# A macaron block with routed experts: when gathers may begin, where routing steps stand in the queues, and pieces of one cut

## The chip, the cores and the metric

The program runs on one core of a Trainium2 chip. A core has five engines that matter here, each with its own queue of instructions worked off in order: TensorE (PE, matmuls; its weight loads are listed as PEld), VectorE (DVE), ScalarE (ACT), GpSimd (POOL) and SyncE (SP, which only issues transfers). Engines wait for each other by semaphores. The metric is the time of one execution on the device in microseconds (us), median of several runs; lower is better.

## The reference

The block works on `x` of 2 x 2048 tokens with 256 features, in three steps:

```python
x = x + 0.5 * ffn(layernorm(x))
x = x + attn(layernorm(x), W_in, b_in, conv_w, conv_b, A, Bp, Cp, Dp, W_out, b_out)
x = x + 0.5 * ffn(layernorm(x))          # the same weights as in the first step

def ffn(x):                               # x: [4096, 256]
    shared_out = swiglu(x, shared_gate, shared_up, shared_down)      # 512 hidden features
    logits = x @ gate_w.T                                            # 8 experts
    top_id, score = argmax(logits), sigmoid(max(logits))
    # routed_out: every token goes through the swiglu of its one expert, scaled by score
    return shared_out + routed_out

def attn(x, ...):
    u = depthwise_conv4(x @ W_in + b_in) + conv_b                    # 512 features
    h_t = tanh(A) @ h_(t-1) + u_t * Bp ;  y_t = Cp @ h_t + Dp * u_t  # state of 16
    return silu(y) @ W_out + b_out
```

## The kernel before, in words

The 4096 tokens are 8 groups (`g`) of 512, or 32 tiles of 128 rows. They stay in SBUF in `acc`. A matmul of fp32 values is made of three (`mm3`, L422 to L424): each operand is split into a high part and a low part. ACT writes the high part (`hT_hi`, `xT_hi`, L879), DVE the low one by a subtraction (L1204; in the attention POOL does one of these, L1821). The queues of all engines are written out by hand; nothing is moved by a scheduler.

**An FFN layer** (L = 0 first, L = 1 last) has three parts on PE: the shared expert for one half of the groups, then the routed slots, then the shared expert for the other half. For routing, DVE scales each normed row by its score (`scale_rows`, L1456, four instructions for a group, k = 0 to 7 in the order `ORDER[L]`), and POOL scatters the rows, one indirect DMA for a tile, to `xs` in DRAM (`scatter`, L1845), sorted by expert. Each expert's rows begin at a new slot of 128 rows, so there are 39 slots, of which as many hold rows as the routing makes. `slot_experts` on DVE (L1291 to L1294) works out which expert each slot has. SP loads a slot (L2042), PE runs it through its expert, SP stores the result to `ys` (L2046). Slot s uses buffer j = s mod 3, and its store counts up the semaphore `s_yst[j]` by 16. The weights of an expert come by two DMAs from POOL (`wr_raw`, `wr_hi`) and POOL subtracts them for the low part `wr_lo`; for the first expert of a layer this cut is made in 3 pieces between scatters (L1877), for the others in one (L1885).

When all 39 slots are stored (`y_all_stored`), POOL gathers the rows back, one indirect DMA for a tile of 128 tokens. It adds them into `acc` (L1915), or, for three groups of the last layer whose `acc` is being added to elsewhere, into `yr` (L2026), from where DVE adds them (L1438). In the last layer PE works on the second shared half meanwhile, and SP stores groups of `out` as they are done (L2115 to L2123).

**The attention** runs in 8 steps n, on groups 0, 4, 1, 5, 2, 6, 3, 7. PE multiplies by `w_in`, DVE runs the convolution (L1531), POOL adds a bias from the recurrence (`add_bias`, L1817, four 128x512 instructions a step) and makes the low part of y (`y_low`, L1821), ACT applies silu and makes the high part, PE multiplies by `w_out`. Before the loop POOL makes the 24 gathers of groups 0, 4, 1, 5, 2 and 6, and in the loop the four of group 3 (at n = 0) and one of group 7 at each of n = 1 to 4, since a group must have its routed rows before its LayerNorm.

Of the kernel before, what the change touches and what calls it, by code (L numbers as in the profile page):

```python
# [21 lines left out]
I32 = mybir.dt.int32  # L22
ALU = mybir.AluOpType
# [7 lines left out]
def build(nc, x, w_routed, w_shared, gate_w, w_in, w_out, vecs, b_in, b_out, ssm_a, ssm_bc, ssm_d, out):  # L31
# [41 lines left out]
    with ExitStack() as ctx:  # L73
        def sb(name, shape, dt, stack=ctx):
            return stack.enter_context(nc.sbuf_tensor(name, shape, dt))
# [45 lines left out]
        pos = sb("pos", [P, NT], I32)  # L121
        slot_e = sb("slot_e", [1, NS], I32)
        after_e = sb("after_e", [1, E], I32)

# [119 lines left out]
        s_wsl = sem("ws_lo_done")  # L244
        s_zero = sem("xs_zeroed")
        s_st = sem("stats_done")
        s_mv = sem("mean_var_done")
# [954 lines left out]
        def _(dve):  # L1202
# [86 lines left out]
            def slot_experts(src):  # L1289

                chained(dve.tensor_tensor(se[:, :, :], sidx[:, :, :].to_broadcast([1, NS, E - 1]),  # L1291
                                       src[0:1, 0:E - 1].unsqueeze(1).to_broadcast([1, NS, E - 1]), ALU.is_ge))
                chained(dve.tensor_reduce(sef[:, :], se[:, :, :], AX.X, ALU.add))
                dve.tensor_copy(slot_e[:, :], sef[:, :]).then_inc(s_tab, 1)  # L1294
# [107 lines left out]
            def first_group(L):  # L1402

                g, after = half_groups(L, 0)[0], half_groups(L, 0)[1]
                n = c_s(L, g)
                if L == 0:
                    s_mult(L, g, 0)
                ends = slot_tables(L)
                if L == 1:
                    s_mult(L, g, 0)  # L1410
                    row_scales(L)
                    scale_rows(L, 0)
                s_mult(L, g, 1)
                if L == 1:
                    add_shared(L, ORDER[L][0])
                s_lo(L, g, 0)
                scale_rows(L, 1)
                dve.wait_ge(s_hl, 4 * n + 1)
                s_mult(L, g, 2)
                s_lo(L, g, 1)  # L1420
                dve.wait_ge(s_hl, 4 * n + 2)
                s_mult(L, g, 3)
                scale_rows(L, 2)
                s_lo(L, g, 2)
                s_lo(L, g, 3)
                xt_kept_lo(L, after)
                slot_experts(ends)
                if L == 0:
                    setup_response()
                scale_rows(L, 3)  # L1430
                scale_rows(L, 4)
                add_shared(L, g)

            def add_rows(g):
# [25 lines left out]
            def shared(L, half):  # L1460
# [3 lines left out]
                for i, g in enumerate(groups):  # L1464
# [3 lines left out]
                    if half == 0 and i == 0:  # L1468
                        first_group(L)
                    else:  # L1470
                        shared_group(L, half, i)
                    if L == 0 and half == 1 and i == 0:
                        cut_w_io()

            SCALED = ({}, {2: (5,), FB: (6,)}, {1: (7,)}, {})

# [246 lines left out]
        def _(pool):  # L1723
# [115 lines left out]
            def scatter(L):  # L1839

                for k, g in enumerate(ORDER[L]):
# [6 lines left out]

                    if k in (1, 3, 5):
                        cut_part(L, k // 2)  # L1850
                    if k == 3:
                        load_hi(L, 1)
                    if k == 6:
                        load_raw(L, 1)
# [10 lines left out]
            def load_expert(L, e, free=None):  # L1865
# [3 lines left out]
                load_hi(L, e)  # L1869

            def cut_part(L, i):

                if i == 0:
                    pool.wait_ge(s_wraw, 16 * (L * E + 1))
                    pool.wait_ge(s_wh, 16 * (L * E + 1))
                ws = slice(i * W // 3, (i + 1) * W // 3)
                ins = pool.tensor_tensor(wr_lo[:, 0, ws], wr_raw[:, ws], f32(wr_hi[:, 0, ws]), ALU.subtract)  # L1877
                if i == 2:
                    ins.then_inc(s_wl, 1)
# [39 lines left out]

            def y_all_stored(L):  # L1920
                for j in range(RING):
                    pool.wait_ge(s_yst[j], 16 * (NS // RING) * (L + 1))

# [33 lines left out]
            for g in range(NG - 1):  # L1957
                r1_rsqrt(g)
                if 2 <= g < 2 + ZERO_STORES - 1:
                    zero_slots(g - 2)  # L1960
            r1_rsqrt(NG - 1)
            zero_slots(ZERO_STORES - 1)
            pool.wait_ge(s_zero, 16 * ZERO_STORES)
            route_rows(0)
# [5 lines left out]
            pool.dma_start(bi_f[:, :], b_in).then_inc(s_wio, 16)  # L1970
            y_all_stored(0)
            pool.wait_ge(s_ye, NS)
            pool.wait_ge(s_sst, 16)
            pool.dma_start(step[:, :, :].rearrange("p i t -> p (i t)"),
                           bass.AP(s_dram, 0, [[0, P], [1, GB * GN]])).then_inc(s_step, 16)
            gather(0, s_ga[0])
            gather(NH, s_ga[NH])
            gather(1, s_ga[1])
            ln2_rsqrt(0)
# [4 lines left out]
            conv_bias(0)  # L1984
            gather(2, s_ga[2])
            ln2_rsqrt(2)
            pool.wait_ge(s_add, 2 * (c_s(0, NH + 2) + 1))
            gather(NH + 2, s_ga[NH + 2])
            for n in range(NG + 4):
# [9 lines left out]
                if live(n - 1):  # L1999
                    y_low(n - 1, 1)  # L2000
                    add_bias(n - 1, 3)
                if 1 <= n <= GT:
                    gather_tile(NG - 1, n - 1, s_ga[NG - 1])
                if live(n) and n >= 2:
# [5 lines left out]
                if live(n):  # L2010
                    add_bias(n, 0)
                    add_bias(n, 1)
                if n == 0:
                    pool.wait_ge(s_add, 2 * NG)
                    gather(3, s_ga[3])
            route_rows(1)
            experts(1)
            y_all_stored(1)

# [150 lines left out]
```

## Time and profile before

| what | value |
|---|---|
| time, median of 3 runs | 873.06 us (871.82 to 874.82) |
| the profiled execution's own time | 875.11 us |
| its span in the trace | 873.3 us |
| PE busy | 827.0 us, 95% |
| DVE busy | 483.2 us, 55% |
| POOL busy | 463.6 us, 53% |
| ACT busy | 391.0 us, 45% |
| DMA, mean over the span | 135 GB/s |

The span is what the trace covers; 1.8 us of the profiled execution's time lie outside it. A row of the timeline gives start and duration in us, the engine, the line and operation, the tile written and those read, and in brackets how long the engine was idle before and what released it. A row with "x4" joins instructions that follow each other. "SPq" and "POOLq" are the engines' queues of DMA issues. An indirect DMA shows as busy POOL time, since POOL makes its descriptors.

### The profile page before, as it was taken

How to read it: one execution, taken by the hardware profiler on the slowest of the kernel's cores; microseconds unless marked ns; L12 is line 12 of the kernel's file. 1: busy time of each engine (PE TensorE's matmuls, PEld its weight loads, DVE VectorE, ACT ScalarE, POOL GpSimd, SP SyncE). 2: the span in 40 equal slices, each digit the busy share in tenths (PEclk: the TensorE clock that was granted, in tenths of full speed). 3: DMA queues.
4: the chain of work that ended last, by engine and by line, in shares of the span. 5: the costliest groups of instructions: out<-in, count | busy, mean ns of one | idle time of the engine just before them, and what ended most of it. 6: DMA issues, size and time to landing. Idle time of an engine off the chain costs nothing.

```text
span 873.3 us, 16172 instructions
## 1 busy us (share of the span) xinstructions
PE 827.0 (95%) x5302; PEld 722.7 (83%) x5303; DVE 483.2 (55%) x971; ACT 391.0 (45%) x766; POOL 463.6 (53%) x437
## 2 busy tenths in 40 slices
PE   4999999999999999988998999999999999999992
PEld 3688888888888878878887988878888888888882
DVE  7878843333333337678987986886333333333352
ACT  4733333433434434556777776333343434343330
POOL 6528860333334018889999982775332243230785
PEclk9989999999999999999999999999999999999997
DMA  9953453555554135330110015245344555511565
GB/s 310 321 208 109 166 177 125 185 199 197 192 204 164 58 97 73 45 53 7 32 38 25 25 50 194 73 169 170 127 167 158 192 204 192 203 50 37 112 171 134
DMA packets 52917, 118.15 MB, mean 135 GB/s; under 512 B 6426, under 2 KB 41380, under 8 KB 48516
## 3 DMA queue, kind: packets, MB, share of 16 engines
q0 software_dynamic: 17536, 74.33, 27.3%
q1 hardware_dynamic: 34834, 43.15, 15.0%
q8 instruction: 31, 0.51, 0.2%
q14 instruction: 18, 0.15, 0.1%
q10 hardware_dynamic: 498, 0.02, 0.0%
HBM read 83.25 MB, written 34.22 MB: 135 GB/s over the span
## 4 chain that ended last, share of the span: by engine, by line
PE 74%; POOL 13%; DVE 6%; issue 3%; DMA 2%; ACT 1%; POOLq 0%; DVEq 0%; ACTq 0%
PE bank L422 22%; PE bank L424 21%; PE bank L423 21%; POOL acc L1915 5%; PE bank L627 4%; DMA wr_hi<-w_routed 2%; PE bank L596 2%; PE bank L489 2%; POOL v L1817 2%; DVE v L1531 2%; POOL wr_lo L1885 2%; DVE xT_lo L1204 1%; POOL yr L2026 1%; POOL hT_lo L1821 1%; PE bank L500 1%
## 5 line engine op out<-in xcount | busy, mean ns | idle before, releaser
L1885 POOL TENSOR_TENSOR wr_lo<-wr_raw,wr_hi 128x3072 fp32r<-128x3072 f32 x14 | 95.5, 6820 | 100.2 <-DMA wr_hi<-w_routed 88.3
L422 PE MATMUL bank<-wr_hi,xT_hi 128*128 x312 | 128.2, 411 | 1.5 <-POOL wr_lo L1885 1.5
L1204 DVE TENSOR_TENSOR hT_lo<-bank,hT_hi 128x512 fp32r<-128x512 f32 x78 | 54.0, 692 | 126.7 <-ACT hT_hi L879 126.7
L424 PE MATMUL bank<-wr_lo,xT_hi 128*128 x312 | 122.6, 393 | 0.0
L423 PE MATMUL bank<-wr_hi,xT_lo 128*128 x312 | 122.1, 391 | 0.0
L1489 DVE TENSOR_TENSOR hf<-sg,bank 128x512 f32<-128x512 f32 x78 | 53.7, 689 | 120.8 <-PE bank L424 120.8
L1915 POOL DMA_INDIRECT acc<-ys_sorted,pos x52 | 86.7, 1667 | 54.1 <-DMA ys_sorted<-rows 39.7
L422 PE MATMUL bank<-xT_hi,ws_hi 128*128 128x512 f32 x256 | 102.7, 401 | 3.9 <-DVE xT_lo L1204 2.6
L423 PE MATMUL bank<-xT_hi,ws_lo 128*128 128x512 f32 x256 | 100.5, 392 | 0.0
L424 PE MATMUL bank<-xT_lo,ws_hi 128*128 128x512 f32 x256 | 100.2, 392 | 0.0
L422 PE MATMUL bank<-wr_hi,hT_hi 128*128 x312 | 94.5, 303 | 3.0 <-DVE hT_lo L1204 3.0
L906 ACT ACTIVATE sg<-bank 128x512 f32<-128x512 f32 x64 | 38.2, 597 | 129.9 <-PE bank L424 129.9
L424 PE MATMUL bank<-wr_lo,hT_hi 128*128 x312 | 88.2, 283 | 0.0
L423 PE MATMUL bank<-wr_hi,hT_lo 128*128 x312 | 88.1, 282 | 0.0
L879 ACT ACTIVATE xT_hi<-bank 128x256 fp32r<-128x256 f32 (+1 forms) x102 | 43.1, 434 | 87.1 <-PE bank L596 81.0
L1300 DVE TENSOR_TENSOR hf<-sg,bank 128x512 f32<-128x512 f32 x64 | 43.6, 683 | 66.0 <-PE bank L424 62.8
L1531 DVE SCALAR_TENSOR_TENSOR v<-bank,vec,v 128x511 f32<-128x511 f32 (+2 forms) x96 | 71.0, 746 | 13.7 <-ACT v L1043 11.1
L969 ACT ACTIVATE sg<-bank 128x512 f32<-128x512 f32 x78 | 46.7, 598 | 67.4 <-PE bank L424 67.4
L422 PE MATMUL bank<-ws_hi,hT_hi 128*128 128x256 f32 x256 | 74.1, 290 | 0.2 <-DVE hT_lo L1204 0.2
L423 PE MATMUL bank<-ws_hi,hT_lo 128*128 128x256 f32 x256 | 72.9, 285 | 0.0
L424 PE MATMUL bank<-ws_lo,hT_hi 128*128 128x256 f32 x256 | 72.9, 285 | 0.0
L963 ACT ACTIVATE rows<-bank 128x256 f32<-128x256 f32 x78 | 30.0, 385 | 89.0 <-PE bank L424 89.0
(243 smaller groups left out, 2147.1 us busy)
## 6 DMA issues: line engine op xcount, KB each, us to landing
wr_raw<-w_routed POOLq DMA_DIRECT2D x16, 1536.0 KB, 7.0
wr_hi<-w_routed POOLq DMA_DIRECT2D x16, 1536.0 KB, 7.8
rows<-xs_sorted SPq DMA_DIRECT2D x78, 128.0 KB, 2.5
ys_sorted<-rows SPq DMA_DIRECT2D x78, 128.0 KB, 1.7
xg<-xT_kept SPq DMA_DIRECT2D x12, 512.0 KB, 4.5
xT_kept<-xTf SPq DMA_DIRECT2D x9, 512.0 KB, 3.2
acc<-x SPq DMA_DIRECT2D x8, 512.0 KB, 9.9
xs_sorted<-zeros POOLq DMA_DIRECT2D x4, 1024.0 KB, 7.3
```

What stands on the lines that cost most here:

```text
L422: pe.matmul(o, a_hi, b_hi, start=start, stop=False, skip_group_check=True)
L423: pe.matmul(o, a_lo, b_hi, start=False, stop=False, skip_group_check=True)
L424: return pe.matmul(o, a_hi, b_lo, start=False, stop=stop, skip_group_check=True)
L879: return act.activation(o, i, ACT.Copy)
L906: act.activation(sg[:, fb % 2, :], G2[fb % 2][:, :], ACT.Silu).then_inc(s_sg, 1)
L969: act.activation(sg[:, 0, :], MG[:, :], ACT.Silu).then_inc(s_msg, 1)
L1204: return dve.tensor_tensor(o, full, f32(h), ALU.subtract)
L1300: dve.tensor_tensor(hf[:, fb % 2, :], sg[:, fb % 2, :], U2[fb % 2][:, :], ALU.mult).then_inc(s_h, 1)
L1489: dve.tensor_tensor(hf[:, 0, :], sg[:, 0, :], MU[:, :], ALU.mult).then_inc(s_mh, 1)
L1531: dve.scalar_tensor_tensor(vb_[:, d:GN], UB[cb % 2][:, 0:GN - d], vec[:, cb, k:k + 1], vb_[:, d:GN], ALU.mult, ALU.add).then_inc(s_tap if ...
L1885: pool.tensor_tensor(wr_lo[:, e % 2, :], wr_raw[:, :], f32(wr_hi[:, e % 2, :]), ALU.subtract).then_inc(s_wl, 1)
L1915: pool.indirect_dma_start(out=acc[:, tt, :], out_offset=None, in_=ys_dram, in_offset=bass.IndirectOffsetOnAxis(ap=pos[:, tt:tt + 1], axis= ...
```

## The change

The diff has four edits.

- **Gathers.** Instead of all 39 stores, POOL waits, for each of the three buffers j, for as many stores as there are slots with rows among those of that buffer. The count is made by four new DVE instructions in `slot_experts` and read into a register of POOL (`y_need`, `value_load`). Slots without rows that a gather never addresses are still computed and stored. In layer 0 the gathers of groups 0, 4, 1 now stand ahead of the wait for the `step` transfer, those of groups 2 and 7 follow it, and the four of group 3 are spread over the steps n = 1 to 3 (2, 1, 1); group 7's leave the loop.
- **Zeros in ys.** A new DMA of 896 KB writes zeros to the last seven slots of `ys` at the start of the program.
- **Later in DVE's queue.** `slot_experts` goes from the first group of the first half to after its third further group; `scale_rows` for k = 4 to 7 each go some steps later.
- **Six pieces.** The first expert's cut is made in 6 pieces of 128x512, one after each of the scatters k = 1 to 6, in place of 3 pieces of 128x1024 after k = 1, 3, 5.

```diff
             def slot_experts(src):
+                each = NS // RING
+                used = se[:, :, :].rearrange("p s e -> p (s e)")[:, 0:NS].rearrange("p (j k) -> p j k", j=RING)
+                chained(dve.tensor_tensor(used, src[0:1, E - 1:E].unsqueeze(1).to_broadcast([1, RING, each]),
+                                          sidx[:, :, :].rearrange("p (k j) a -> p j (k a)", j=RING), ALU.is_gt))
+                chained(dve.tensor_reduce(sef[:, 0:RING], used, AX.X, ALU.add))
+                chained(dve.tensor_scalar(sef[:, 0:RING], sef[:, 0:RING], 16.0, None, ALU.mult))
+                chained(dve.tensor_copy(y_need[:, :], sef[:, 0:RING]))
...
                 xt_kept_lo(L, after)
-                slot_experts(ends)
                 if L == 0:
                     setup_response()
                 scale_rows(L, 3)
-                scale_rows(L, 4)
                 add_shared(L, g)
+                return ends
...
                         shared_group(L, half, i)
+                    if half == 0 and i == 2:
+                        slot_experts(ends)
...
-            SCALED = ({}, {2: (5,), FB: (6,)}, {1: (7,)}, {})
+            SCALED = ({}, {1: (4,), FB: (5,)}, {1: (6,), 3: (7,)}, {})
...
-                    if k in (1, 3, 5):
-                        cut_part(L, k // 2)
+                    if 1 <= k <= CUTS:
+                        cut_part(L, k - 1)
                     if k == 3:
                         load_hi(L, 1)
-                    if k == 6:
+                    if k == CUTS:
                         load_raw(L, 1)
...
-            def y_all_stored(L):
+            LAST_ROWS = {1: (0, 1), 2: (2,), 3: (3,)}
+
+            def rows_stored(L):
+                most = 16 * (NS // RING)
                 for j in range(RING):
-                    pool.wait_ge(s_yst[j], 16 * (NS // RING) * (L + 1))
+                    need = pool.value_load(y_need[0:1, j:j + 1], min_val=16 * (NT // RING), max_val=most)
+                    wait_apart(pool, s_yst[j], need + L * most)
...
+            pool.dma_start(ys_slot[:, NT:NS, :], zeros[:, 0:NS - NT, :]).then_inc(s_yz, 16)
             pool.wait_ge(s_zero, 16 * ZERO_STORES)
             route_rows(0)
```

On POOL, after the last expert of layer 0 (`bi_f` is a bias that is loaded there, `step` the transfer that the recurrence needs, `ve` the start of a LayerNorm's rsqrt), the queue of before:

```order
L1970 DMA bi_f<-b_in 1x16x32
L1974 DMA step<-step_response 128x2048
L1915 DMA acc<-ys_sorted,pos 128x256 x12
L1734 TENSOR_SCALAR ve<-mv 128x4
L1737 TENSOR_TENSOR rstd<-ve,mhalf 128x4
```

and now:

```order
L1990 DMA bi_f<-b_in 1x16x32
L1940 TENSOR_LOAD y_need
L1940 ISA x2
L1940 TENSOR_LOAD y_need
L1940 ISA x2
L1940 TENSOR_LOAD y_need
L1940 ISA x2
L1929 DMA acc<-ys_sorted,pos 128x256 x12
L1997 DMA step<-step_response 128x2048
L1929 DMA acc<-ys_sorted,pos 128x256 x8
L1744 TENSOR_SCALAR ve<-mv 128x4
```

Three register loads came in, and the twelve gathers moved ahead of the `step` transfer, with eight more behind it.

On POOL, steps n = 0 and n = 1 of the attention (`v` and `cbs` are `add_bias`; `hT_lo` is `y_low`; the four rows on `ve`, `rstd` and `shift` are a LayerNorm's rsqrt), before:

```order
L1817 TENSOR_TENSOR v<-v,cbs 128x512 x2
L1915 DMA acc<-ys_sorted,pos 128x256 x4
L1821 TENSOR_TENSOR hT_lo<-v,hT_hi 128x512
L1817 TENSOR_TENSOR v<-v,cbs 128x512
L1734 TENSOR_SCALAR ve<-mv 128x4
L1737 TENSOR_TENSOR rstd<-ve,mhalf 128x4
L1760 TENSOR_TENSOR ve<-mv,rstd 128x4
L1763 TENSOR_SCALAR shift<-ve 128x4
L1821 TENSOR_TENSOR hT_lo<-v,hT_hi 128x512
L1817 TENSOR_TENSOR v<-v,cbs 128x512
L1915 DMA acc<-ys_sorted,pos 128x256
L1821 TENSOR_TENSOR hT_lo<-v,hT_hi 128x512
```

and now:

```order
L1827 TENSOR_TENSOR v<-v,cbs 128x512 x2
L1831 TENSOR_TENSOR hT_lo<-v,hT_hi 128x512
L1827 TENSOR_TENSOR v<-v,cbs 128x512
L1744 TENSOR_SCALAR ve<-mv 128x4
L1747 TENSOR_TENSOR rstd<-ve,mhalf 128x4
L1770 TENSOR_TENSOR ve<-mv,rstd 128x4
L1773 TENSOR_SCALAR shift<-ve 128x4
L1831 TENSOR_TENSOR hT_lo<-v,hT_hi 128x512
L1827 TENSOR_TENSOR v<-v,cbs 128x512
L1929 DMA acc<-ys_sorted,pos 128x256 x2
L1831 TENSOR_TENSOR hT_lo<-v,hT_hi 128x512
```

The four gathers ahead of the first `y_low` are gone, and at the next place for gathers there are two instead of one.

On DVE, the end of layer 1's first group and the start of the next (`hf` is a product of the shared expert that PE waits for by way of its parts, `more_rows` are the scaled rows of k = 3 and k = 4, L1291 to L1294 are `slot_experts`), before:

```order
L1204 TENSOR_TENSOR xT_lo<-xg,xT_hi 128x512 x2
L1291 TENSOR_TENSOR se<-sidx,ne 1x273
L1293 TENSOR_REDUCE sef<-se 1x39
L1294 CAST slot_e<-sef 1x39
L1456 TENSOR_SCALAR more_rows<-acc,mv,rscale 128x256 x8
L1349 SCALAR_TENSOR_TENSOR acc<-bank,acc 128x512 x2
L1300 TENSOR_TENSOR hf<-sg,bank 128x512 x2
```

and now:

```order
L1206 TENSOR_TENSOR xT_lo<-xg,xT_hi 128x512 x2
L1464 TENSOR_SCALAR more_rows<-acc,mv,rscale 128x256 x4
L1358 SCALAR_TENSOR_TENSOR acc<-bank,acc 128x512 x2
L1309 TENSOR_TENSOR hf<-sg,bank 128x512
L1464 TENSOR_SCALAR more_rows<-acc,mv,rscale 128x256 x4
```

Seven instructions left the stretch ahead of `hf`: the three of `slot_experts` and four of the eight scalings, which now stand behind the first `hf`. PE's, ACT's and SP's queues are the same as before.

## Rows read from the trace of the kernel before

**Rows 1.** The page's first part: engine, busy us (share of span), instructions.

```profile
PE 827.0 (95%) x5302; PEld 722.7 (83%) x5303; DVE 483.2 (55%) x971; ACT 391.0 (45%) x766; POOL 463.6 (53%) x437
```

**Rows 2.** Windows: stretch, us; PE, PEld, DVE, ACT, POOL busy; PE clock; DMA; GB/s.

```profile
383.00:470.00 87.00, 78.23 (x548) 68.83 (x547) 73.91 (x151) 62.58 (x136) 82.03 (x102) 1.00 0.12 25
...
550.00:613.80 63.80, 62.09 (x355) 54.27 (x354) 48.61 (x81) 20.97 (x37) 45.62 (x43) 1.00 0.43 147
...
858.00:874.00 16.00, 0.02 (x1) 0.00 (x0) 2.52 (x3) 0.00 (x0) 6.91 (x4) 0.58 0.48 110
```

**Rows 3.** Timeline of the end: SP's stores, POOL's first and last gather.

```profile
804.55 0.33 SPq L2046 DMA_DIRECT2D ys_sorted<-rows  x1
...
808.18 0.33 SPq L2046 DMA_DIRECT2D ys_sorted<-rows  x1
...
810.80 1.68 POOL L1915 DMA_INDIRECT acc<-ys_sorted,pos  x1 [39.73 <-DMA ys_sorted<-rows]
...
861.48 0.97 SPq L2120 DMA_DIRECT2D out<-acc  x2
...
864.29 1.53 POOL L1915 DMA_INDIRECT acc<-ys_sorted,pos  x1 [0.30 <-issue]
...
868.21 0.37 SPq L2123 DMA_DIRECT2D out<-acc  x1
```

**Rows 4.** The chain that ended last, around the first gather: start, us, what.

```profile
808.18 1.71 DMA ys_sorted<-rows
...
810.03 0.78 issue
```

**Rows 5.** Timeline of POOL and ACT in the attention.

```profile
386.71 0.62 ACT L879 ACTIVATE hT_hi<-v 128x512 fp32r<-128x512 f32 x1
...
389.26 1.54 POOL L1915 DMA_INDIRECT acc<-ys_sorted,pos  x1 [0.31 <-issue]
390.25 1.90 POOL L1821 TENSOR_TENSOR hT_lo<-v,hT_hi 128x512 fp32r<-128x512 f32 x1
...
397.60 1.30 POOL L1817 TENSOR_TENSOR v<-v,cbs 128x512 f32<-128x512 f32 x1
...
461.79 0.63 ACT L1048 ACTIVATE v<-v 128x512 f32<-128x512 f32 x1 [5.15 <-POOL v L1817]
```

**Rows 6.** Timeline of PE in the attention: a stall.

```profile
390.42 0.50 PE L422 MATMUL bank<-xT_hi,win_hi 128*128 128x512 f32 x1 [2.17 <-DVE xT_lo L1204]
```

**Rows 7.** Timeline of layer 1's first groups: DVE, POOL's cut, PE.

```profile
561.64 0.42 DVE L1291 TENSOR_TENSOR se<-sidx,ne 1x273 f32<-1x273 f32 x1
...
562.66 5.45 DVE L1456 TENSOR_SCALAR more_rows<-acc,mv,rscale 128x256 f32<-128x256 f32 x8
...
569.95 0.50 PE L422 MATMUL bank<-xT_hi,ws_hi 128*128 128x512 f32 x1 [1.37 <-DVE hf L1300]
...
590.83 3.51 DVE L1204 TENSOR_TENSOR hT_lo<-hf,hT_hi 128x512 fp32r<-128x512 f32 x1
...
591.39 2.40 POOL L1877 TENSOR_TENSOR wr_lo<-wr_raw,wr_hi 128x1024 fp32r<-128x1024 f32 x1
```

**Rows 8.** Timeline at layer 1's first slot; DMA issues (KB each, us to landing).

```profile
610.94 3.83 SPq L2042 DMA_DIRECT2D rows<-xs_sorted  x4
...
614.03 0.38 PE L596 MATMUL bank<-ident,rows 128*128 128x128 f32 x2
...
rows<-xs_sorted SPq DMA_DIRECT2D x4, 128.0 KB, 2.1
```

**Rows 9.** Program's start: timeline of POOL; the page's DMA issues.

```profile
42.56 0.55 POOL L1863 DMA_DIRECT2D wr_hi<-w_routed  x1
...
77.32 2.38 POOL L1877 TENSOR_TENSOR wr_lo<-wr_raw,wr_hi 128x1024 fp32r<-128x1024 f32 x1
...
xs_sorted<-zeros POOLq DMA_DIRECT2D x4, 1024.0 KB, 7.3
```

**Rows 10.** Timeline of POOL behind the attention's seventh step: one more `y_low`.

```profile
470.73 2.35 POOL L1821 TENSOR_TENSOR hT_lo<-v,hT_hi 128x512 fp32r<-128x512 f32 x1
```

More of the change, by code:

```diff
@@ L122, in build @@
         slot_e = sb("slot_e", [1, NS], I32)
+        y_need = sb("y_need", [1, RING], I32)
         after_e = sb("after_e", [1, E], I32)
@@ L245, in build @@
         s_zero = sem("xs_zeroed")
+        s_yz = sem("ys_end_zeroed")
         s_st = sem("stats_done")
@@ L1468, in shared @@
                     if half == 0 and i == 0:
-                        first_group(L)
+                        ends = first_group(L)
                     else:
                         shared_group(L, half, i)
+                    if half == 0 and i == 2:
+                        slot_experts(ends)
                     if L == 0 and half == 1 and i == 0:
                         cut_w_io()
-            SCALED = ({}, {2: (5,), FB: (6,)}, {1: (7,)}, {})
+            SCALED = ({}, {1: (4,), FB: (5,)}, {1: (6,), 3: (7,)}, {})
             MXT, MU, MHT = B[0], B[3], B[4]
@@ L1869, in load_expert @@
                 load_hi(L, e)
+            CUTS = 6
             def cut_part(L, i):
                 if i == 0:
+                    if L == 0:
+                        pool.wait_ge(s_yz, 16)
                     pool.wait_ge(s_wraw, 16 * (L * E + 1))
                     pool.wait_ge(s_wh, 16 * (L * E + 1))
-                ws = slice(i * W // 3, (i + 1) * W // 3)
+                ws = slice(i * W // CUTS, (i + 1) * W // CUTS)
                 ins = pool.tensor_tensor(wr_lo[:, 0, ws], wr_raw[:, ws], f32(wr_hi[:, 0, ws]), ALU.subtract)
-                if i == 2:
+                if i == CUTS - 1:
                     ins.then_inc(s_wl, 1)
@@ L1970, in _ @@
             pool.dma_start(bi_f[:, :], b_in).then_inc(s_wio, 16)
-            y_all_stored(0)
+            rows_stored(0)
+            gather(0, s_ga[0])
+            gather(NH, s_ga[NH])
+            gather(1, s_ga[1])
             pool.wait_ge(s_ye, NS)
@@ L1975, in _ @@
                            bass.AP(s_dram, 0, [[0, P], [1, GB * GN]])).then_inc(s_step, 16)
-            gather(0, s_ga[0])
-            gather(NH, s_ga[NH])
-            gather(1, s_ga[1])
+            gather(2, s_ga[2])
+            gather(NG - 1, s_ga[NG - 1])
             ln2_rsqrt(0)
@@ L1984, in _ @@
             conv_bias(0)
-            gather(2, s_ga[2])
             ln2_rsqrt(2)
@@ L2001, in _ @@
                     add_bias(n - 1, 3)
-                if 1 <= n <= GT:
-                    gather_tile(NG - 1, n - 1, s_ga[NG - 1])
+                for t in LAST_ROWS.get(n, ()):
+                    if n == 1 and t == 0:
+                        pool.wait_ge(s_add, 2 * NG)
+                    gather_tile(3, t, s_ga[3])
                 if live(n) and n >= 2:
@@ L2012, in _ @@
                     add_bias(n, 1)
-                if n == 0:
-                    pool.wait_ge(s_add, 2 * NG)
-                    gather(3, s_ga[3])
             route_rows(1)
             experts(1)
-            y_all_stored(1)
+            rows_stored(1)
             pool.wait_ge(s_add, 2 * (NG + NH + 1))
```

## The prediction, made before the changed kernel ran

> **What bounds the kernel now.** I read the page's busy times first. PE is busy 827.0 of the span's 873.3 us [rows 1], so a gain can only come from the 46 us in which PE stands, or from work taken off PE, and the change takes none off. Next I read the windows, to see where PE stands in places that the change touches [rows 2]. There are three. After 858 PE is done (0.02 us busy of 16.00) and the program only ends. In the attention, 383 to 470, it is busy 78.23 of 87.00 us and so idle 8.8. In layer 1's first groups, 550 to 613.8, it is idle 63.80 - 62.09 = 1.7 us. The granted clock is 1.00 in the two stretches where PE works, so a stall there costs its own length.
>
> The end is read from the timeline and the chain of waits. Store 37 is issued at 804.55 and the last one, 38, at 808.18 [rows 3]; that lands after 1.71 us, and after 0.78 us more the first gather starts [rows 4], at 810.80. From there POOL makes its 32 gathers without a gap but the 0.30 us between two of them, the last from 864.29 to 865.82. The last store of `out` follows at 868.21 and the program ends at 873.3. So the end is a row of POOL work hung on the landing of store 38, and whatever that comes earlier the end comes earlier too, until another thing is late.
>
> In the attention POOL is busy 82.03 of 87.00 us, more than any other engine [rows 2]. ACT waits for it, once for 5.15 us [rows 5]. The first `y_low` has its input at 386.71 + 0.62 = 387.33, but stands behind four gathers, the last of which starts at 389.26; its row ends at 390.25 + 1.90 = 392.15 [rows 5].
>
> **The change part by part.** *The end.* Which slots hold rows follows from the routing of the reference's inputs: 36 of 39 in layer 0 and 38 of 39 in layer 1. In layer 1 the gathers then wait for store 37 in place of 38. That removes 808.18 - 804.55 = 3.63 us. What it adds is a register load. Slot 37 has buffer 1, POOL asks for buffers 0, 1, 2 in this order, and so the load for buffer 2 stands behind the wait that ends last. No row shows a register load by itself. It may cost nothing, if it runs under the wait; the nearest row is the 0.78 us of issue ahead of the first gather [rows 4], and it may add as much again. I take 0.5, nearer to that row, so the gain is 3.1 us, between 2.85 and 3.63. What is queued behind the waits on POOL is gathers alone. Next late would be the two stores at 861.48, which follow the shared expert's last add on DVE. With the 873.3 - 868.21 = 5.1 us that a store is ahead of the end [rows 3] they would end at 866.6, before 873.3 - 3.1 = 870.2, so they do not take over.
>
> The Trainium skill, page "DMA: Bandwidth & Descriptors", section "Latency and other measured facts", gives a tensor load a floor of about 600 ns; no row here shows one. By that figure the gain at the end would be 3.0 us.
>
> *The attention.* The loop loses four of its eight gathers from POOL, and the first `y_low` loses the four ahead of it. Without them it can end at 387.33 plus 1.30, the time of such an instruction where it does not wait [rows 5], which is 388.6 in place of 392.15: 3.5 us earlier. At n = 1 one more gather stands there than before, 1.54 + 0.31 = 1.85 us [rows 5], so the lead is about 1.7 for three steps; at n = 4 a gather is gone and it is 3.5 again. PE's idle time of 8.8 us is not all POOL's: 2.17 us at 390.42 are a wait for DVE's `xT_lo` [rows 6], where no work with `w_out` is there yet to fill. So at most 6.6 can come back, and at least the 1.7 of the middle steps if POOL is what holds the loop. I take 3.5, since POOL's lead at the end of the loop is what the routed layer starts from. The eight gathers that go ahead of the loop (groups 2 and 7) lie in time in which POOL waits for DVE and for stores, and the L0 gathers start three stores earlier; I cost both at nothing. If that cover were gone, four more gathers of 1.85, 7.4 us, would come onto the start of the loop.
>
> *Layer 1's first groups.* DVE scales eight tiles in one row, 5.45 us from 562.66, with `slot_experts` ahead of it (0.42 us its first instruction), and PE then stalls 1.37 us for `hf` [rows 7]. Four of the eight scalings and `slot_experts` leave, and the four new instructions, at 0.42 like the one shown at most, 1.7 us, come where DVE idles. DVE's `hT_lo` at 590.83 took 3.51 us while a cut of 2.40 us ran on POOL [rows 7]; with pieces of half the size I expect half the block. So most of PE's 1.7 us can go. But the stretch ends in the first slot: its load is issued at 610.94 and lands after 2.1, at 613.04, and PE's transposes of it start at 614.03 [rows 8]. That slack of 1.0 is all that PE may move up, as the load hangs on the last scatters and the weight load, which do not come earlier. I take 1.0, between nothing and 1.7. For layer 0, where PE hardly stalls, I take 0.2.
>
> First what the rows show of two engines at once: `hT_lo`, 3.51 us, overlaps the cut of 2.40, where the cut has the time it has elsewhere [rows 7]; and at 470.73 a POOL subtraction of 128x512 took 2.35 us [rows 10] in place of 1.30 [rows 5]. The Trainium skill, page "SBUF — State Buffer", section "Who interferes with whom", says that a DVE instruction with two SBUF inputs and a GpSimd one exclude each other for the whole instruction, and who issues first decides. By this rule six pieces block DVE for half as long each but may themselves be blocked six times in place of three. The trace agrees with both halves. What the second would cost is the third rival below.
>
> *The zeros.* 896 KB ahead of the first weight loads: as 1024 KB took 7.3 us [rows 9], 896/1024 of it is 6.4. The loads are issued by 42.56 and first read by the cut at 77.32 [rows 9]; with 6.4 us more there is cover. Cost nothing.
>
> Sum: 3.1 + 3.5 + 1.0 + 0.2 = 7.8 us. The sum is made against the profiled execution, 875.11 us (its span and 1.8 around it), which would become 867.3; that execution lies 2.05 us above the median of the runs, so the median of 873.06 becomes **865.3**.
>
> **The rivals.** *The attention gives nothing back.* DVE is busy 73.91 of 87.00 us there [rows 2], and the chain through it may hold the loop just as POOL did. Against it speaks ACT's 5.15 us on POOL. Then 4.3 us stay, 868.8. *All comes back:* 6.6 + 3.6 + 1.7 + 0.2 = 12.1, or 861.0. For it: POOL is the fullest engine in the loop. Against it: the wait at 390.42 is one on DVE, and others may be.
>
> *Slower, by the pieces.* If each of the six takes 2.35 us, like the row at 470.73, and not 1.2, POOL is 6 x 2.35 - 3 x 2.40 = 6.9 us later per layer; less the slack of 1.0 the first slot and PE behind it are 5.9 later, 11.8 for both layers. The gains of the end and the attention, 6.6, stay, so +5.2: 878.3. It decides the sign if the pieces cost some 1.9 us each: 6 x 1.9 - 7.2 = 4.2, less 1.0, twice, is 6.4. Against it: DVE has an instruction on its rows only part of the time there (48.61 of 63.80 busy [rows 2]), and the long pieces took 2.40 in spite of it.
>
> *It does not do what it says*: a wait or the register loads eat the lead at the end, or PE's stalls move on. That is within 0.3% of before, 2.6 us, which is about what a measurement of this kernel can tell from no change: 870.4 to 875.7.
>
> **How the numbers follow.** The forecast has a chance of 0.57, nothing from the attention 0.15, all back 0.08, slower by the pieces 0.07, no change 0.13. The range goes from 861.0, where all comes back, to 870.2, which is what the end gives alone at its lower bound (873.06 - 2.85); that takes in the first three cases, 0.80. Faster by over 0.3% are the first three, 0.80; the same 0.13; slower 0.07.
>
> **What would show it.** In the last layer the first gather starts some 4 to 5 us after store 37 is issued, ahead of store 38's landing; the chain's end is still POOL's gathers and the last `out` store. In the attention PE's idle time falls from 8.8 to about 5, and the first `y_low` ends less than 2 us after its ACT input. Pieces of the cut take 1.2 to 1.4 us. The stall at `hf` in layer 1's first group is gone, and PE's first slot starts no more than 1.0 us earlier against the group before. I am wrong if the pieces take nearly 2 us, if a register load takes over a microsecond, or if DVE rows replace POOL's as what ACT and PE wait for in the loop.

## The result and the profile after

The changed kernel takes 869.16 us (median of 6 runs, 867.82 to 869.60) beside 873.00 for the kernel before: a ratio of 0.995, 95% interval 0.9941 to 0.9960. A second measurement, made later with experiments, gave 867.78 beside 873.16, a ratio of 0.9940 (0.9924 to 0.9955). So it is faster, by 3.8 to 5.4 us, inside the range given (861.0 to 870.2), but with only about half of the 7.8 us forecast. The question is where the rest went.

The windows of the changed kernel, which answer to [rows 2], with the same columns:

```profile
383.00:470.00 87.00, 80.42 (x569) 70.73 (x568) 76.95 (x155) 65.10 (x141) 78.37 (x101) 1.00 0.08 19
...
550.00:613.80 63.80, 62.82 (x368) 55.66 (x367) 45.13 (x82) 20.72 (x37) 49.51 (x41) 1.00 0.45 149
```

In the same stretch of the attention PE is busy 2.2 us more than before, in that of layer 1's first groups 0.7 more. The timeline of the changed kernel, first of POOL, then PE and SP, answers to [rows 3, 5, 7, 8]:

```profile
387.42 1.29 POOL L1831 TENSOR_TENSOR hT_lo<-v,hT_hi 128x512 fp32r<-128x512 f32 x1 [3.86 <-ACT hT_hi L881]
...
562.16 1.31 POOL L1891 TENSOR_TENSOR wr_lo<-wr_raw,wr_hi 128x512 fp32r<-128x512 f32 x1
...
609.64 0.44 PE L598 MATMUL bank<-ident,rows 128*128 128x128 f32 x2 [0.98 <-DMA rows<-xs_sorted]
...
804.56 1.67 POOL L1929 DMA_INDIRECT acc<-ys_sorted,pos  x1 [36.80 <-issue]
...
857.72 1.53 POOL L1929 DMA_INDIRECT acc<-ys_sorted,pos  x1 [0.30 <-issue]
...
861.44 0.37 SPq L2143 DMA_DIRECT2D out<-acc  x1
```

The first `y_low` now waits for ACT and not behind gathers; a piece of the cut takes 1.3 us; PE waits 0.98 us for the first slot's load, which it did not before; the first gather starts 6.2 us earlier on the trace's clock.

PE's queue is the same 5302 matmuls in both kernels. So the start of the n-th matmul in one trace less its start in another is a lag, and where the lag changes, time was won or lost. For this I took a second trace of each kernel (two of the runs below): before with a span of 871.8 us, changed with 867.1. The lag of changed against before, stage by stage:

| stage | change of the lag, us |
|---|---|
| program start, to matmul 500 | +1.47 |
| layer 0, first groups | -0.45 |
| layer 0, 39 slots and second half | +0.40 |
| attention | -2.99 |
| layer 1, first groups | -2.55 |
| layer 1, first slot | +0.60 |
| layer 1, slots and second half | +0.88 |
| from PE's end to the span's end | -2.08 |
| sum | -4.72 |

The gains are 8.07 us. Three losses, +1.47, +1.28 in the two rows of slots, and +0.60, take 3.35 of them. None of the first two was in the sum of the prediction. The first holds for this pair of traces; between the two first traces it is +0.01, and the next section says why.

### The profile page after: what moved, and what is told of

Its sections match the earlier page's. It is cut to its first block, busy times and chain, and to the rows that moved or that the text cites. A ratio compares the mean times of both kernels' runs of the same rounds, so it can differ in the third digit from the quotient of the medians.

```text
span 867.8 us, 16211 instructions
## 1 busy us (share of the span) xinstructions
PE 827.1 (95%) x5302; PEld 719.2 (83%) x5303; DVE 484.1 (56%) x979; ACT 390.6 (45%) x766; POOL 466.7 (54%) x444
## 4 chain that ended last, share of the span: by engine, by line
PE 73%; POOL 13%; DVE 5%; issue 4%; DMA 3%; ACT 0%; POOLq 0%; DVEq 0%; SPq 0%; ACTq 0%
PE bank L424 21%; PE bank L426 21%; PE bank L425 21%; POOL acc L1929 4%; PE bank L629 4%; DVE v L1541 2%; PE bank L598 2%; DMA wr_hi<-w_routed 2%; POOL xs_sorted L1855 2%; PE bank L491 2%; POOL wr_lo L1899 2%; POOL yr L2046 1%; POOL v L1827 1%; PE bank L502 1%; POOL hT_lo L1831 1%
## 5 line engine op out<-in xcount | busy, mean ns | idle before, releaser
L424 PE MATMUL bank<-wr_hi,xT_hi 128*128 x312 | 130.2, 417 | 1.0 <-POOL wr_lo L1899 1.0
L1873 POOL DMA_DIRECT2D wr_hi<-w_routed x16 | 9.0, 564 | 115.1 <-PE bank L426 115.1
```

Of the source, the lines that this page charges most:

```text
L424: pe.matmul(o, a_hi, b_hi, start=start, stop=False, skip_group_check=True)
```

## The experiments

Unless said otherwise, an experiment is the changed kernel with the edit shown, timed beside the kernel before on the same chip.

### Both kernels again

> The changed kernel once more, for a second trace of it beside the runs below and a time from the same chip. Theory (the 1.1 us that PE waits for the first slot's load in the last layer, in the first trace alone of four, is the luck of how long the last scatters take to land): the wait is under 0.3 us here, PE's end some 1 us earlier than in the first trace, the median still 869.2 or somewhat under. Rival (it belongs to the change): 1 us of wait again, 869.2.

> The kernel before, for a second trace. Theory (the first trace of before, 875.11 us, was 2 us over the median by the length of the program's start and of the row of gathers, which vary from one execution to the next): PE's hundredth to five-hundredth matmul come up to 2 us earlier than in the first trace, the stalls in the attention and the last layer's first groups are the same as there, and the time is near 873. Rival (the stalls themselves vary): they differ by more than 0.5 us.

Measured: 867.78 us for the changed kernel, whose PE waits 0.38 us at the first slot in place of 0.98; 873.66 for the kernel before, with the same stalls as in its first trace (1.38 us at `hf` for 1.37; PE busy 78.17 of 87.00 in the attention for 78.23). Its matmul 500 comes 1.67 us earlier than in the first trace. So the stalls repeat to a tenth of a microsecond, the start of the program and the wait at the first slot do not. The first trace of before lost its time at the start to the granted clock, the second did not. Windows as in [rows 2], first trace and second:

```profile
42.00:48.00 6.00, 5.84 (x46) 5.19 (x50) 3.06 (x9) 3.86 (x7) 1.12 (x2) 0.50 0.85 315
```

```profile
42.00:48.00 6.00, 5.60 (x77) 4.79 (x76) 4.60 (x14) 4.99 (x9) 1.13 (x2) 1.00 0.70 246
```

A clock of 0.50 is the lower of its two levels, 1.2 GHz; PE made 46 matmuls there in place of 77. What PE did just ahead does not tell the two apart: from 36 to 41 it was busy 3.77 of 5.00 us in both.

At that start the two second traces, both at a clock of 1.00, differ in one place. First before, then changed, ACT and PE:

```profile
44.59 1.09 ACT L902 ACTIVATE xTf_odd<-bank 128x512 f32<-128x512 f32 x2 [0.95 <-PE bank L489]
...
46.29 0.64 PE L500 MATMUL bank<-xTf_odd,gw_f 128*32 128x128 f32 x16
```

```profile
46.55 1.09 ACT L904 ACTIVATE xTf_odd<-bank 128x512 f32<-128x512 f32 x2 [2.94 <-DMA xT_kept<-xTf_odd]
...
47.78 0.65 PE L502 MATMUL bank<-xTf_odd,gw_f 128*32 128x128 f32 x16 [1.45 <-ACT xTf_odd L904]
```

ACT may write `xTf_odd` only when SP's store of its last contents to `xT_kept` has landed. POOL issues the new 896 KB of zeros for `ys` at 35.80, and in the changed kernel this store takes so long that PE waits 1.45 us. Such a wait, 1.2 to 1.5 us, stands in seven of the eleven traces of kernels with the new zeros and in none of the three without. In the other four of the eleven, as in the first trace of before, the clock fell to 0.50 near 41 us, for 3.4 or 6.8 us; in all five PE came to this place only at 47.9 to 48.0 and then waited for nothing. So the wait costs 1.2 to 1.5 us where the clock holds and nothing where it falls, and what it costs the median is not known. A kernel without the zeros, or with them later, was not tried, so that they are the cause is read from the traces and not shown by an edit.

### The address of the routed weights

In the slots nothing waits longer than before, but each takes 0.023 us more. The new tile `y_need` pushes all later tiles on by 32 bytes in SBUF, the routed weights among them.

```diff
-        sb("base_pad", [P, 24], F32)
+        sb("base_pad", [P, 16], F32)
```

> The changed kernel with base_pad 8 columns smaller, so that the routed weights stand at the SBUF addresses that they had before (the new tile y_need pushed them on by 32 bytes, from 166528, a multiple of 64, to 166560). Theory (addresses): the median slot, 4.870 us in the changed kernel and 4.847 before, goes back to 4.847, and 78 slots of 0.023 us make 1.8: 867.4 us. Rival (the slower slots come from something else that the change brought): slot 4.870 and 869.2 us.

And the reverse, on the kernel before:

```diff
         slot_e = sb("slot_e", [1, NS], I32)
+        sb("y_need", [1, RING], I32)
```

> The kernel before with nothing added but an unused tile of 12 bytes where the change puts y_need, so that the later tiles stand 32 bytes further on. Theory (addresses): the median slot goes from 4.847 to 4.870 us and the time from 873.0 to 874.8. Rival (something else in the change slows the slots): slot 4.847 and 873.0 us.

Measured: 866.55 us (ratio to before 0.9927, 0.9914 to 0.9941) and 873.69 beside 872.71 (1.0015, 1.0004 to 1.0025). The first matmul of a slot and of the tenth after it: before, before with the shift, changed, changed with the old addresses:

```profile
709.00 0.27 PE L596 MATMUL bank<-ident,rows 128*128 128x128 f32 x1
...
757.46 0.38 PE L596 MATMUL bank<-ident,rows 128*128 128x128 f32 x2
```

```profile
708.36 0.38 PE L597 MATMUL bank<-ident,rows 128*128 128x128 f32 x2
...
757.06 0.38 PE L597 MATMUL bank<-ident,rows 128*128 128x128 f32 x2
```

```profile
705.95 0.38 PE L598 MATMUL bank<-ident,rows 128*128 128x128 f32 x2
...
754.64 0.38 PE L598 MATMUL bank<-ident,rows 128*128 128x128 f32 x2
```

```profile
704.89 0.27 PE L598 MATMUL bank<-ident,rows 128*128 128x128 f32 x1
...
753.36 0.38 PE L598 MATMUL bank<-ident,rows 128*128 128x128 f32 x2
```

Ten slots take 48.46, 48.70, 48.69 and 48.47 us. The pitch goes with the address, in both directions. Its price is less than the 1.8 us expected: the shift alone costs 1.0 us (0.4 to 2.2). From the start of the first slot to that of the last, both layers added, the seven traces with the shifted addresses take 370.5 to 370.7 us and the seven with the old ones, of all kernels here, 368.9 to 369.8, so the 1.28 of the table is what the addresses can account for. Each beside its own run of the kernel before, the one with the old addresses gains 0.8 to 2.3 us more than the changed one in its two measurements; that is the right sign and size, the interval too wide for more.

### The end

```diff
-            rows_stored(1)
+            y_all_stored(1)
```

> The changed kernel, but in the last layer POOL waits for all 39 stores again. Theory (the end hangs on the first gather, and that on the landing of a slot's store): first gather 3.0 us later against PE, 869.2 + 3.0 = 872.2 us. Rival (the end is set by PE's last matmuls and the stores behind them): 869.2, no change.

Measured: 870.96 us (0.9977, 0.9968 to 0.9987). That is 1.8 more than the first measurement of the changed kernel, but on another occasion; beside its own run of before it gains 1.75 us, where the changed kernel gained 3.8 and 5.4, so the price is 2.1 to 3.6 us, and the 3.0 expected lie within. The first gather starts 46.92 us ahead of PE's last matmul, in both traces of before 46.94, in those of changed 49.90 and 49.91: 2.97 us, as expected. In the trace, of an execution 1 us under the median, the row from first to last gather, the same 32 instructions, took 51.81 us and 53.2 in the changed kernel, so 1.4 came back there by luck of the gathers.

The chain around the first gather, of the second trace of changed, answers to [rows 4]:

```profile
800.49 1.71 DMA ys_sorted<-rows
...
802.30 0.29 POOLq L1940
...
802.94 0.81 issue
803.75 1.67 POOL acc L1929
```

From landing to gather it is 803.75 - 802.20 = 1.55 us; before it was 810.80 - 809.89 = 0.91. So the register load behind the last wait costs 0.64, with the two instructions that work on its value and the wait that uses it. The load itself is the 0.29 at 802.30, and the next instruction starts 0.03 later. The Trainium skill, page "DMA: Bandwidth & Descriptors", section "Latency and other measured facts", gives a tensor load a floor of about 600 ns. The trace does not agree: 0.29 is under it. The trace of before has such loads too, POOL's twelve of `after_e` (L1904), 0.29 in the median.

### The attention

The edit puts the gathers of layer 0 back to their places: groups 0, 4 and 1 behind the `step` transfer, 2 behind `conv_bias(0)`, 3 at n = 0, and group 7 into the loop.

```diff
-                for t in LAST_ROWS.get(n, ()):
-                    if n == 1 and t == 0:
-                        pool.wait_ge(s_add, 2 * NG)
-                    gather_tile(3, t, s_ga[3])
+                if 1 <= n <= GT:
+                    gather_tile(NG - 1, n - 1, s_ga[NG - 1])
...
+                if n == 0:
+                    pool.wait_ge(s_add, 2 * NG)
+                    gather(3, s_ga[3])
```

> The changed kernel with the gathers of layer 0 in the places of before (groups 0, 4, 1 behind the step transfer, 2 behind the first recurrence bias, 3 at n = 0, 7 one at each of n = 1 to 4), though they still begin when the slots with rows are stored. Theory (POOL's gathers held the attention loop): PE's idle time from 383 to 470 goes from 6.6 back to about 8.8 us and the time to 869.2 + 3.0 = 872.2. Rival (the attention went faster for another reason, or its gain is lost at the first slot): 869.2.

Measured: 869.89 us (0.9967, 0.9955 to 0.9980). The attention is as before, window and timeline:

```profile
383.00:470.00 87.00, 78.29 (x549) 68.60 (x549) 74.36 (x151) 62.74 (x136) 82.01 (x102) 1.00 0.12 25
```

```profile
389.28 1.54 POOL L1929 DMA_INDIRECT acc<-ys_sorted,pos  x1 [0.30 <-issue]
390.25 1.91 POOL L1831 TENSOR_TENSOR hT_lo<-v,hT_hi 128x512 fp32r<-128x512 f32 x1
```

The lag gained in the attention falls from 2.99 to 0.5 us, so it is the gathers' places that give it, and the theory stands. Yet beside its own run of before this kernel gains 2.8 us, so the time rose by 1.0 to 2.6 us against the two measurements of the changed one. Part of it is the first slot, where this kernel lost 0.1 and not 0.6; the other part is at the end. After POOL's last gather ends, this program ends 7.46 us later (span 868.13; 859.14 + 1.53), as both traces of before do. In the changed kernel it is 8.52 us in both traces (867.08 - 857.03 - 1.53), and 8.5 in every other kernel with the new order of gathers whose end hangs on POOL. So the new order costs 1.06 us at the end. What POOL does in that time no row shows, and why the order should matter stays open. PE's own waits in the attention were for DVE even before, 7.7 of 8.6 us, with 0.9 for POOL's `hT_lo`; ACT's for POOL's `v` were 18.4 us there and are 13.4 in the changed kernel. I read this as POOL holding PE mostly by way of ACT and DVE; the 6.5 us of PE's waits that are left are all for DVE.

### Layer 1's first groups

Three pieces in place of six:

```diff
-                    if 1 <= k <= CUTS:
-                        cut_part(L, k - 1)
+                    if k in (1, 3, 5):
+                        cut_part(L, k // 2)
...
-            CUTS = 6
+            CUTS = 3
```

> The changed kernel with the first expert's cut in 3 pieces after k = 1, 3, 5 again. Theory (a piece on POOL holds DVE's hT_lo up for its own length): of the 2.5 us that PE gains in the last layer's first groups the two small steps of 0.4 go, the 1.7 at the first group's hf stay: 869.2 + 0.8 = 870.0. Rival (the pieces matter for nothing, or cost POOL time): 869.2 or less.

`slot_experts` and the scalings in their old places, six pieces kept:

```diff
                 xt_kept_lo(L, after)
+                slot_experts(ends)
...
                 scale_rows(L, 3)
+                scale_rows(L, 4)
...
-            SCALED = ({}, {1: (4,), FB: (5,)}, {1: (6,), 3: (7,)}, {})
+            SCALED = ({}, {2: (5,), FB: (6,)}, {1: (7,)}, {})
```

> The changed kernel with slot_experts and the scalings of k = 4 to 7 in the places of before, six pieces kept. Theory (PE's stall at hf came from DVE's queue): the stall of 1.4 us is back in the last layer's first group, 869.2 + 1.7 = 870.9. Rival (the stall came from the long cut that ran into DVE's scalings and is gone with six pieces): 869.2.

Measured: 869.32 us with three pieces (0.9956, 0.9941 to 0.9971) and 871.33 with the old places (0.9973, 0.9960 to 0.9986), beside 867.78 for the changed kernel on the same chip. The intervals of the three pieces and of the changed kernel overlap, and the old places cost 3.6 us where 1.7 was expected; their trace, of an execution 2.2 us under the median, shows 1.6 us of it in this stage, and where the rest went stays open. PE, DVE and POOL with three pieces:

```profile
588.36 3.69 DVE L1206 TENSOR_TENSOR hT_lo<-hf,hT_hi 128x512 fp32r<-128x512 f32 x2
...
588.48 2.41 POOL L1891 TENSOR_TENSOR wr_lo<-wr_raw,wr_hi 128x1024 fp32r<-128x1024 f32 x1
...
591.50 0.39 PE L424 MATMUL bank<-ws_hi,hT_hi 128*128 128x256 f32 x1 [1.02 <-DVE hT_lo L1206]
```

and with the old places:

```profile
560.00 4.45 DVE L1465 TENSOR_SCALAR more_rows<-acc,mv,rscale 128x256 f32<-128x256 f32 x8
...
561.60 1.30 POOL L1890 TENSOR_TENSOR wr_lo<-wr_raw,wr_hi 128x512 fp32r<-128x512 f32 x1
...
566.30 0.50 PE L424 MATMUL bank<-xT_hi,ws_hi 128*128 128x512 f32 x1 [1.30 <-DVE hf L1309]
```

In the traces both edits are needed: a long cut holds up DVE's `hT_lo` and, moved, makes a new stall of 1.02 us; the old places bring the stall at `hf` back, 1.30 for 1.37, though the cut in it is now half as long. The six pieces of either layer all took 1.29 to 1.32 us and waited for nothing.

### The first slot

Two edits on the kernel with the old addresses try to take away PE's wait there. The 1536 KB load of the second expert behind the last scatters:

```diff
-                    if k == CUTS:
+                    if k == NG - 1:
                         load_raw(L, 1)
```

> The changed kernel with the routed weights at their old addresses (as in the run with a smaller base_pad, 866.55) and the load of the second expert's raw weights behind the last four scatters instead of ahead of them. Theory (the first slot's load waits for scatters that share the DMA with that 1536 KB load; they landed 3.5 to 4.6 us after the last issue): they land in about 2, the slot's load is issued 1.5 us or more earlier, and PE's wait at the first slot, 0.1 to 1.1 us, goes: 866.0 (865.5 to 866.5). Rival (the weights then come too late for the second expert): over 867.

Or a group earlier, with the pieces:

```diff
-                    if 1 <= k <= CUTS:
-                        cut_part(L, k - 1)
+                    if k < CUTS:
+                        cut_part(L, k)
...
-                    if k == CUTS:
+                    if k == CUTS - 1:
```

> The changed kernel with the routed weights at their old addresses, and the six pieces after the scatters k = 0 to 5, so that the second expert's raw weights are loaded one group of scatters (some 6 us) earlier. Theory (PE's first slot waits for scatters that share the DMA with that load, and moving it behind them made it share with the slot's own load instead): the load is through before the last scatters, the slot's load is issued 2 us or less after the last scatter, and PE waits for it less than 0.1 us: 865.5 to 866.5. Rival (the wait is not the load's doing): 866.6 or more, with a wait as in the other runs.

Measured: 869.16 us (0.9947, 0.9932 to 0.9962) and 868.67 (0.9944, 0.9929 to 0.9959), both slower than the kernel without these edits: 4.0 and 4.3 us gained on before, where that gained 6.2 on its own occasion. With the load last, SP, POOL and PE:

```profile
602.60 0.96 POOL L1855 DMA_INDIRECT xs_sorted<-more_rows,pos  x1 [0.30 <-issue]
603.55 0.58 POOL L1870 DMA_DIRECT2D wr_raw<-w_routed  x1
...
605.10 6.50 SPq L2062 DMA_DIRECT2D rows<-xs_sorted  x4
...
610.80 0.44 PE L598 MATMUL bank<-ident,rows 128*128 128x128 f32 x2 [1.00 <-DMA rows<-xs_sorted]
```

The scatters do land in 1.5 us, but the slot's own load, now beside the 1536 KB, takes over 5 in place of 2 and PE waits 1.00 us, and 0.94 at the first slot of layer 0. The theory named the right transfer, and the edit only moved it onto the next one that PE waits for. With the load a group earlier the wait is gone, and the slot is loaded at 600.75. But the first piece now meets DVE at another place:

```profile
552.81 2.74 DVE L1464 TENSOR_SCALAR more_rows<-acc,mv,rscale 128x256 f32<-128x256 f32 x4
...
552.99 1.31 POOL L1891 TENSOR_TENSOR wr_lo<-wr_raw,wr_hi 128x512 fp32r<-128x512 f32 x1
```

The four scalings take 2.74 us in place of 1.38, and PE waits 1.3 us for the `hT_lo` behind them.

### A shorter row of gathers at the end

A gather that adds costs POOL 1.54 us and 0.30 between two, one that does not 0.95 and 0.30. Two edits on the kernel with the old addresses let eight more gathers go without addition, DVE adding the rows: first groups 0 and 1 (their place in `ADDED`, and a list `APART` in the place of `LATE` wherever `yr` is used, with `yr` two groups larger), then groups 7 and 2, where also the last store of `out` waits for DVE's sum.

```diff
-        ADDED = [{}, {3: (LATE[0],)}, {2: (LATE[1],), FB: (LATE[2],)}]
+        ADDED = [{}, {3: (LATE[0],)}, {1: (0,), 2: (LATE[1],), 3: (1,), FB: (LATE[2],)}]
+        APART = (LATE[0], 0, LATE[1], 1, LATE[2])
```

> The changed kernel with the routed weights at their old addresses, and in the last layer the eight gathers of groups 0 and 1 go, like those of three other groups, without addition into yr, from where DVE adds them (1.2 us a group). Theory (the end is POOL's row of 32 gathers, one for 1.85 us with addition and 1.25 without): the row from first to last gather goes from 53.1 to 48.3 us, and the end 4.8 us earlier: 866.6 - 4.8 = 861.8. Rival (with a shorter row PE's end and the stores behind it set the end, or DVE's added work holds PE up): not under 865.

```diff
-        ADDED = [{}, {3: (LATE[0],)}, {2: (LATE[1],), FB: (LATE[2],)}]
+        ADDED = [{}, {1: (7,), 3: (LATE[0],)}, {2: (LATE[1],), FB: (LATE[2],)}]
+        APART = (7, LATE[0], LATE[1], LATE[2], 2)
...
                     add_shared(L, g)
+                    if L == 1 and g == LATE[-1]:
+                        add_rows(GATHERED[-1])
```

> The changed kernel with the routed weights at their old addresses, and in the last layer the eight gathers of groups 7 and 2 (second and last of the row), in place of groups 0 and 1 as in the run before, go without addition into yr, from where DVE adds them. The longest stretch of gathers without addition is so 8 and not 20, and a group with addition stands between each two. Theory (PE's instructions came late there because of the long stretch of such gathers around 836 us): PE runs on as in the kernel with the old addresses, the row from first to last gather is 48.3 us, and the end, which hangs on POOL, is 4.8 us earlier: 861.8 (861 to 863). Rival (any gathers of this kind in place of the others delay PE's instructions, or a wait on DVE for them holds PE up): PE ends later than 853 and the time is over 866.

Measured: 872.41 us (0.9988, 0.9977 to 0.9999) with groups 0 and 1, 864.91 (0.9910, 0.9893 to 0.9926) with groups 7 and 2. The row of gathers is 47.3 and 47.7 us long, 5.8 and 5.4 shorter where 4.8 were expected. With groups 0 and 1 PE pays for it and ends 13.3 us later than without the edit. 1.6 of that is a wait for DVE's `hT_lo` at 834; then come, window and timeline:

```profile
836.00:852.00 16.00, 9.87 (x27) 6.40 (x28) 0.02 (x1) 0.00 (x0) 12.01 (x11) 0.68 0.40 85
```

```profile
839.72 0.28 PE L427 MATMUL bank<-ws_lo,hT_hi 128*128 128x256 f32 x1 [1.13 <-issue]
...
851.98 1.29 DVE L1359 SCALAR_TENSOR_TENSOR acc<-bank,acc 128x512 f32<-128x512 f32 x2 [16.03 <-remote]
```

PE makes 27 matmuls in 16 us and waits for no semaphore that the profile shows. DVE's sum at 851.98 needs matmuls that the profile shows done by 841.4, and yet begins only when POOL's last gather, which began at 849.52, is over. The clock is not the start of it: it falls to 0.50 at 841.8, and in the 5.8 us ahead of that PE was busy only 2.46.

The DMA packets of the trace show one fetch of 16 KB of instructions at 836.18 in the kernel without this edit, and at 851.12 here. That looks like PE running out of instructions, but it does not follow. In the thirteen other traces that fetch begins when PE is at matmul 5207 to 5212, so it goes with PE's place in its queue. Here it begins at matmul 5220, and the stalls begin at matmul 5195, ahead of that place. So the fetch is late because PE is; why PE stands is not known.

With groups 7 and 2 PE loses less, most of it in one stall:

```profile
822.98 1.38 DVE L1359 SCALAR_TENSOR_TENSOR acc<-bank,acc 128x512 f32<-128x512 f32 x2 [7.70 <-remote]
...
826.72 0.80 PE L425 MATMUL bank<-xT_hi,ws_hi 128*128 128x512 f32 x1 [3.63 <-DVE hf L1310]
...
848.77 1.31 POOL L2049 DMA_INDIRECT yr<-ys_sorted,pos  x1 [0.30 <-issue]
...
858.49 0.37 SPq L2146 DMA_DIRECT2D out<-acc  x1
```

PE ends 5.4 us later than it would with its earlier lag, so the theory holds in part only: 3.6 us are this stall, and for 3.4 us from 826.36 the granted clock was 0.50. The stall need not be DVE's doing. DVE had itself waited until 822.98 for matmuls that the profile shows at 816.62 and 817.34, as in the run before. The program ends at 861.8, 3.3 us after the last store and 13 after the last gather began, so here the store sets the end. In [rows 3] it ended 5.1 us after the last store, because POOL was later still. This version, 864.91 us, beats both kernels.

## Why the prediction was half right

- **The end: mechanism right, size off.** Predicted 3.1 us. The first gather came 2.97 us earlier against PE, with 0.64 for the register load and what stands behind it, for my 0.5. That no row shows a register load was true of the rows I had taken and not of the trace, where one takes 0.29. But I took the last store and 5.1 us behind it as what ends the program. It is POOL, which is done 7.46 or 8.52 us after its last gather, and the new order of gathers costs 1.06 of that. 2.08 us were left.
- **The attention: right.** Predicted 3.5, measured 2.99, and 0.5 when the gathers go back. PE's idle time in the window is 6.6 us and not the 5 forecast; the `y_low` ends 1.3 us after it begins on its ACT input, as said. The rival that DVE holds the loop (868.8) came near the measured time by chance; its mechanism is refuted as what held the loop before, though what PE still waits for there is DVE. So my upper bound, 6.6 us of PE's idle time for POOL to give back, had put too little down to DVE. The cover for the eight gathers ahead of the loop held.
- **Layer 1's first groups: the limit was mis-sized.** Predicted 1.0 for a slack of 1.0 at the first slot. PE won 2.55, because the slot's load came earlier too, and lost 0.60 there (1.2 in the first trace, 0 to 0.5 in the other kernels that keep these loads): 1.95. Layer 0 gave 0.45 for 0.2.
- **The pieces.** The slower rival needs 1.9 us a piece and more; they took 1.3. The page "SBUF — State Buffer" of the Trainium skill, section "Who interferes with whom", names both directions of blocking. For the pieces the runs show the one, DVE held up by a piece for its length (2.74 for 1.38, beside a piece of 1.31), and not the other, which [rows 10] shows in the attention (2.35 for 1.30).
- **The zeros: wrong where the clock holds.** "Cost nothing" looked at who reads the weights behind them. It missed who else uses the DMA at that time: a store of SP, the buffer that it frees, ACT and PE. That is the +1.47 of the second pair of traces; where the clock fell at that time it cost nothing, and no edit took the zeros out.
- **The addresses: missing.** A tile of 12 bytes has no instruction, and I gave it no cost. It took 1.0 us alone and 1.28 in the sum by stage, and the runs show it in both directions.

By terms: 2.08 + 2.99 + 1.95 + 0.45 = 7.5 us of gains for the 7.8 predicted, less 1.47 and 1.28 that the sum did not have, is 4.7, for this pair of traces; the medians say 3.8 and 5.4.

## What to carry to other kernels

Where an added transfer is costed at nothing, follow each transfer that is in flight beside it to the buffer that it frees, not only those queued behind it. A new small tile ahead of matmul operands is an edit of their addresses; compare the pitch of an undisturbed loop before and after. And when an engine's queue is unchanged, compare its n-th instruction in both traces: the places where the lag steps are the ledger that the sum must meet. Read the granted clock of a stretch before a step there is put down to the change.

## What the runs showed of the hardware

- The same slots took 4.847 us with the routed weights at a multiple of 64 bytes and 4.870 with them 32 bytes further, in every trace of either kind.
- A program whose last work is POOL's gathers ended 7.46 us after the last gather's end, or 8.52 us, each to 0.02 us, by the order of gathers much earlier in the program.
- In the run with 20 gathers without addition in a row, PE made 27 matmuls in the 16 us from 836 to 852, without a wait for a semaphore that the profile shows, until the last gather was over; the cause is open.
- In 5 of 14 traces the granted clock fell to 0.50 near 41 us, for 3.4 or 6.8 us. In the first two traces of the kernel before, one with the fall and one without, PE was busy 3.77 of the 5 us ahead of it alike.
- A register load on POOL took 0.29 us, and what worked on its value and waited with it brought that to 0.64 on the path.
